# A decoder layer: the order of scores, sums and transposes in three softmax steps of the cross attention

## What was changed

In steps 4, 5 and 6 of each block the order on TensorE was scores, first half of the sums, transposes, second half of the sums. It becomes first half of the sums, scores, second half of the sums, transposes. The other steps and the other engines keep their order.

```diff
                 for s in range(12):
                     if 4 <= s < 7:
+                        contexts(blk, s - 4, (0,))
                         cross_scores(blk, s)
-                        contexts(blk, s - 4, (0,))
+                        contexts(blk, s - 4, (1,))
                         cross_weights_T(blk, s - 3)
-                        contexts(blk, s - 4, (1,))
                     else:
```

## The computation

```
q_hk = (hidden_q @ Wq.T).reshape(B, S, H, K)
q_big = rope(einsum('bshk,hkq->bshq', q_hk, w_kc_q))
kv_r = rope(kv_c)
q_r = einsum('bshq,hqr->bhsr', q_big, W_qr)
k_r = einsum('bld,hdr->bhlr', kv_r, W_kr)
scores = einsum('bhsr,bhlr->bhsl', q_r, k_r)
attn = softmax(scores, axis=-1)
ctx_c = einsum('bhsl,bld->bhsd', attn, kv_r)
ctx_lat = einsum('bhsd,hkd->bhsk', ctx_c, w_kc_kv)
return ctx_lat.transpose(0, 2, 1, 3).reshape(B, S, H * K) @ Wo.T
```

## Where the time went without the edit

| | |
|---|---|
| time, median of 3 | 681.92 us |
| profiled execution: its own time, its span | 682.53 us, 680.3 us |
| PE busy | 624.4 us (92%) |
| DVE busy | 504.0 us (74%) |
| ACT busy | 348.3 us (51%) |
| POOL busy | 257.5 us (38%) |
| chain that ended last | PE 73%, DVE 9%, ACT 8% |
| granted TensorE clock, mean | 0.973 |

### Profiler output for the unedited kernel

One profiled execution on the slowest core, in us unless ns is written; L12 is line 12 of the kernel. 1 busy time (PEld: TensorE's weight loads), 2 busy tenths in 40 slices (PEclk: granted clock), 3 DMA queues, 4 the chain that ended last, 5 costly groups with the idle time before them and its releaser, 6 DMA issues.

```text
span 680.3 us, 15361 instructions
## 1 busy us (share of the span) xinstructions
PE 624.4 (92%) x5650; PEld 467.5 (69%) x5650; DVE 504.0 (74%) x1210; ACT 348.3 (51%) x1206; POOL 257.5 (38%) x233
## 2 busy tenths in 40 slices
PE   3787999998899999999999999999978899999991
PEld 2556777777788567676676666776745688888881
DVE  4898899998467797648986499855887965745585
ACT  1467999998581015721267022750448656455540
POOL 2104000000003855733376643866427233464331
PEclk9897999998799999999999999999989999999997
DMA  8799990000000000000000300002063133343467
GB/s 286 180 368 326 339 313 8 2 2 2 1 1 17 16 1 3 1 16 1 2 2 9 105 13 2 1 18 94 2 204 124 55 86 88 107 135 125 137 197 240
DMA packets 42008, 61.77 MB, mean 91 GB/s; under 512 B 15280, under 2 KB 36272, under 8 KB 41328
## 3 DMA queue, kind: packets, MB, share of 16 engines
q1 hardware_dynamic: 36528, 49.23, 23.8%
q0 software_dynamic: 3744, 10.26, 4.1%
q10 hardware_dynamic: 1664, 1.31, 0.7%
HBM read 48.44 MB, written 31.38 MB: 117 GB/s over the span
## 4 chain that ended last, share of the span: by engine, by line
PE 73%; DVE 9%; ACT 8%; issue 3%; DMA 3%; POOL 2%; SPq 1%; another core or an unknown queue 0%; POOLq 0%; ACTq 0%; DVEq 0%
PE bank L361 62%; PE bank L370 11%; DMA wkv_s<-in_L_xattn_w_kc_kv 2%; DVE m L1146 2%; ACT kbd L1570 1%; DVE wlo L1427 1%; ACT vbd L1556 1%; POOL r L1838 1%; ACT ex L1690 1%; SPq L1906 1%; ACT ex L1580 1%; ACT xth L1536 1%; DMA gb<-results 1%; DVE x L1493 0%; DMA results<-ys,place 0%
## 5 line engine op out<-in xcount | busy, mean ns | idle before, releaser
L1838 POOL TENSOR_TENSOR r<-m,m 128x512 f32<-128x512 f32 x80 | 104.4, 1329 | 101.2 <-DVE m L1146 87.6
L1146 DVE TENSOR_TENSOR m<-bank,cst 128x512 f32<-128x512 f32 x192 | 121.9, 685 | 24.0 <-PE bank L361 18.9
L1690 ACT ACTIVATE ex<-bank,nmax 128x64 f32<-128x64 f32 x256 | 73.1, 340 | 27.5 <-DVE nmax L1393 27.5
L361 PE MATMUL bank<-xth,wbh 128*128 128x512 f32 x192 | 80.1, 417 | 0.1
L361 PE MATMUL bank<-xth,wbl 128*128 128x512 f32 x192 | 75.3, 392 | 0.0
L361 PE MATMUL bank<-xtl,wbh 128*128 128x512 f32 x192 | 75.0, 391 | 0.0
L1673 ACT ACTIVATE qc<-bank 128x512 f32<-128x512 f32 x32 | 17.4, 595 | 100.0 <-PE bank L361 100.0
L1886 POOL DMA_INDIRECT results<-ys,place x46 | 44.4, 965 | 63.1 <-ACT ys L1765 55.3
L361 PE MATMUL bank<-wop,qc 128*128 128x256 f32 x256 | 62.5, 389 | 0.3 <-DVE x L1422 0.2
L361 PEld LDWEIGHTS bank<-wop,qc 128*128 128x128 f32 x256 | 46.4, 189 | 15.6 <-issue 9.2
L1580 ACT ACTIVATE ex<-bank,nmax 128x64 f32<-128x64 f32 x256 | 54.2, 360 | 1.6 <-DVE nmax L1048 1.5
(11 more groups left out here) (221 smaller groups left out, 1505.0 us busy)
## 6 DMA issues: line engine op xcount, KB each, us to landing
slots<-in_fill SPq DMA_DIRECT2D x1, 13416.0 KB, 52.5
xs<-slots SPq DMA_DIRECT2D x46, 129.0 KB
slots<-in_fill SPq DMA_DIRECT2D x1, 5160.0 KB, 61.0
gb<-results SPq DMA_DIRECT2D x16, 256.0 KB
wo_s<-in_L_xattn_Wo SPq DMA_DIRECT2D x1, 2048.0 KB, 17.4
wq_s<-in_L_xattn_Wq SPq DMA_DIRECT2D x1, 2048.0 KB, 11.7
wraw<-in_L_ffn_Wg SPq DMA_DIRECT2D x8, 256.0 KB, 3.7
wraw<-in_L_ffn_Wu SPq DMA_DIRECT2D x8, 256.0 KB, 3.9
```

The lines of the kernel that those rows point to most:

```text
L361: return e.matmul(o, l, r, start=start, stop=stop, skip_group_check=True)
L1146: last = e.tensor_tensor(m4[n % 2][m][:, :].rearrange("p (b s) -> p b s", s=S), products[half][:, :].rearrange("p (b s) -> p b s", s=S), t ...
L1690: last = e.activation(ex[b % 4][:, h * 64:(h + 1) * 64], score_banks(b)[odd][:, n * 64:(n + 1) * 64], ACT.Exp, bias=nmax[b % 4][:, 4 * odd ...
L1838: last = e.tensor_tensor(rope[n % 6][half][:, :], m4[n % 2][first][:, :], m4[n % 2][second][:, :], op)
```

## Forecast, written ahead of the run

The prediction took TensorE to bound blocks 0 to 2 and waits around the loop of scores, maximum, exponentials and transposes block 3; -1.4 + 1.6 + 1.3 = +1.5 us, less a little slack, gave 683.3 us, range 681.6 to 684.9.

## Measured

About level: a run takes 0.24% less time than it did.

The changed kernel took 681.11 us (median of 20 runs), beside 682.86 us for the kernel before, measured again with it: ratio 0.9976, 95% interval 0.9964 to 0.9987. It is faster by 0.24%, 1.6 us. The 20 runs of either kernel are spread over 3 to 4 us (679.84 to 683.99, and 681.27 to 684.61), so the difference is that of the medians and their interval, not of single runs. The forecast was 683.3 us, with a range from 681.6 to 684.9. The profiled execution took 680.61 us, its span is 678.4 us.

The account below looks back on a forecast made before the run.

Parts of the forecast that it names:

- The gain of a step: Softmax steps of blocks 0 to 2: fewer tile form changes gain 0.1 to 0.2 us in each of nine, 1.4 in all.
- two changes too many: Blocks 0 to 2: the new order changes the tile form twice less per step, in each of nine steps.
- The late copy: Between second and third steps, ScalarE's later weights copy delays sums: 0.8 us in block 0, 0.4 in blocks 1 and 2.
- the first delay: Block 3, middle step: scores stand behind sums waiting for VectorE's copy, so the maximum moves 1.1 us, to about 514.9.
- the path behind it: Block 3: exponentials, VectorE's table work, last maximum and expert weight splitting follow the late maximum; 1.3 us reach the end.
- The way to a faster kernel that the prediction named: Fewer tile changes give 0.25 us each, VectorE's table work absorbs block 3's delay: 680.5 us; chance of faster 0.12.

## Looking back

### Why the prediction was wrong

The main cause of the outcome: in blocks 0 to 2 TensorE has no slack, and with the new order the four groups of matmuls of a middle step (steps 4, 5 and 6 of the loop: first sums, scores, second sums, transposes) take 1.83 us on it and not 2.22, 0.39 less. Net of waits the three blocks lose 2.51 us, and block 3 gives back 0.85. With the new order in blocks 0 to 2 only, the kernel took 680.32 us beside 682.67 (ratio 0.9944, 0.9918 to 0.9971), and its block 3 was as long as before. The forecast was 683.3 us, 681.6 at the lowest; the changed kernel took 681.11, beside 682.86 for the kernel before.

- **The gain of a step was mis-sized.** This is the step that failed. The prediction saw that the tile form, 64x64 for sums and scores and 128x128 for transposes, changes less often, and put 0.1 to 0.2 us on a step, 1.4 us in nine. Measured: 0.39 in a step, 3.4 us in nine (2.51 net, and 0.91 of added waits). A kernel in which only the first sums and the scores changed places, with the transposes still between the halves of the sums, kept its four changes of form and had no gain in the four groups (2.21 us). A kernel with the transposes ahead of the sums and scores, with two changes of form, had the gain again (1.95 us, and 0.09 less behind the products). From start to start the transposes took 0.58 us before, where 64x64 sums follow them, and 0.41 after, where a 128x128 product does, and the three 64x64 groups went from 1.64 to 1.42 us together. That makes 0.39 us for two changes of form, nearly 0.2 each.
- **It also counted two changes too many.** Two fewer in each of nine steps would be eighteen, and 1.4 us for them is 0.08 each. In block 0 nothing stands between the second and the third of these steps, so only four went there, and sixteen in all; the measured 3.4 us for sixteen is 0.2 each. That the changes of form are what costs the time rests on this count and on the kernels above with four and with two of them in a step; no run varied the tile form alone, with the groups in place.
- A change of form leaves no idle time on TensorE in the trace. It is inside the lengths of the rows on both sides, and shows in distances from start to start, compared with and without the change.
- The Trainium skill, TensorEngine Tiling (Array Packing), Key Properties, says that changing the tiling mode drains TensorE, while different tiles of one mode can load and multiply in parallel. The trace fits it: in the changed kernel the second sums' first matmuls start at 436.89, among the last of the scores, and never among those of the transposes.
- **The late copy was foreseen, and priced too high.** The transposes come later, and with them ScalarE's copy of the weights, which the next step's first sums need. The prediction took 0.8 us in block 0 and 0.4 in each of blocks 1 and 2, 1.6 in all. The waits for the copy are 0.69, 0.32 and 0.32 us, 1.33, and block 0 had already waited 0.42 us there for VectorE, so they add 0.91.
- **In block 3 the first delay was right, the path behind it was not, and the size was too large.** The prediction had the scores held behind sums that wait for VectorE's copy, the maximum 1.1 us late, the exponentials and VectorE's table work behind it, and 1.3 us at the end. The maximum was 1.12 us late, the end 0.85. The delay went on through VectorE's copy of that step's sums, which releases the sums of the next step and, behind them, its scores. Before, this copy started 1.70 us behind the maximum, as it waited for the second half of the sums behind the transposes; after, 1.44 us. That took 0.26 us off, and 0.86 went on to the table work and the last maximum. The exponentials of that step were 0.83 us late as well, held by ScalarE's copy behind the late transposes, but they ended (516.12) while VectorE was busy with the next step's maximum (515.93 to 516.62), so it did not wait for them, and the chain that ended last doesn't pass them.
- With the transposes put first and the scores still behind the first sums, block 3 was 1.03 us longer, with ScalarE's copy early: the scores' place is enough. The late transposes are a second path of nearly the same length: with the scores first and the transposes last in block 3, the maximum was in time again (13.48 us behind the first scores, 13.42 before) and block 3 still lost 0.73 us, part of it in a wait between the two halves of the sums that the changed kernel doesn't have.
- **The sum.** Forecast -1.4 + 1.6 + 1.3 = +1.5 us. Measured -3.4 + 0.9 + 0.85 = -1.65 us. The sign turned on the first term alone: with the other two as forecast, -3.4 would still have given -0.5. The way to a faster kernel that the prediction named, with more gained from each step (0.25 us) and block 3's delay absorbed by VectorE's table work, was right in its first half. Its second half was not: the table work was 0.87 us late and the last maximum 0.84. Its time of 680.5 us doesn't follow from its own terms either: nine times 0.25 against 1.6 of waits is -0.65, which gives 681.3 from 681.92.

### What to carry to other kernels

Where TensorE is the limit, keep groups of small matmuls of one tile form together and put 128x128 groups next to each other, and count the changes of form over the whole sequence of groups, not within one step; measure a change of form by distances from start to start on both sides of it, not by idle time. Where a loop waits on its own results instead, as in the last block, the same order can cost time, so choose the order stage by stage: the new order in the first three blocks and the old in the last took 680.32 us, the lowest median of the six kernels, though its interval still overlaps with that of the new order everywhere.

### What the runs showed of the hardware

In block 3 the granted clock of TensorE fell to half, 1.2 GHz, in every one of these kernels, after TensorE had been mostly idle between the first scores: in the kernel before it was busy 0.70 of the 3.00 us from 504.00 to 507.00. Added up from the mean granted clock of windows like these, TensorE was at half clock for about 3.4 us with the old order in block 3 and for about 6.8 us with each of the new ones. The windows before:

```profile
504.00:507.00 3.00, 0.70 (x32) 0.56 (x32) 1.91 (x4) 3.00 (x16) 1.04 (x1) 0.92 1.06 347
507.00:508.00 1.00, 1.00 (x4) 0.71 (x4) 0.93 (x4) 1.00 (x6) 0.46 (x1) 0.50 1.08 364
...
510.00:512.00 2.00, 1.65 (x16) 0.64 (x10) 1.54 (x4) 1.77 (x9) 0.90 (x1) 1.00 1.11 349
```

and after, where 508.00 is 510.47 on the clock of before:

```profile
504.50:508.00 3.50, 3.46 (x69) 2.82 (x73) 3.36 (x13) 2.02 (x9) 1.04 (x1) 0.50 1.09 368
508.00:510.00 2.00, 2.00 (x22) 0.99 (x15) 1.60 (x4) 1.51 (x8) 1.20 (x2) 0.50 1.10 347
```

This made the transposes of step 4 late in the changed kernel (they took 1.11 us and not 0.66), but not the sums of step 5, which started 13.27 us behind the first scores and 13.26 before. Why the new orders keep the clock low for longer was not tried.

In the trace of before, VectorE's last addition in blocks 1 and 2 waited over 2 us on something outside the core's engines, and TensorE came 0.28 and 0.34 us later into the next group; in the traces of the changed kernel and the four experiments it didn't. VectorE before (after, it waited 1.14 us at this place, for TensorE):

```profile
385.06 0.42 DVE L1422 TENSOR_TENSOR x<-bank,x 128x256 f32<-128x256 f32 x1 [2.13 <-remote]
```

With one trace of the kernel before, it can't be said whether that wait belongs to it or to that execution. The block lengths above leave it out, and account for the timed ratios without it.
